# Frequency convolution with swapped halves, chunk borders on all four quarters of the array, issued per group one stage after its affine

## The edit

The host swaps the upper and lower 64 features in the third and fourth chunk of every four, in the data and in all weights by feature, and swaps them back in the output. A group's convolution is then, for each of two banks: chunks 0 and 4 (bank 0) and 1 and 5 (bank 1) by one 128x128 weight, chunks 3 and 7 and chunks 2 and 6 by another, with 256 columns each; then the border taps, in two rounds of four 64x64 matmuls with 256 columns, each of the four on its own quarter of the array. Groups alternate between two pairs of banks (half of `pf`, and `py`). The convolution of group s - 2 is issued in stage s and waits for the first affine of the next group. The GELU, the residual addition and the gram follow by whole groups.

```diff
-        attn_ps, conv_ps = pf[:, 0], pf[:, 1]
+        attn_ps, conv_ps = pf[:, 0], [pf[:, 1], py[:, :, :]]
...
+        def by_bank(x, g, half):
+
+            group = x[:, GC * g:GC * (g + 1), 1:T + 1].rearrange("p (b c) t -> p c b t", c=4)
+            return group[:, half:4 - half:3 - 2 * half]
...
@@ -315,6 +318,8 @@
                                                     bias=bias[:, c:c + 1], scale=scale[:, c:c + 1])
                         if also is not None:
                             last = also(i)
+                        if lead is not None and i == 0:
+                            last.then_inc(lead, 1)
                     if part is None or i1 == GC:
                         last.then_inc(z_used, 1)
@@ -337,14 +342,15 @@
 
                     for s in range(NG + 2):
                         if s < NG:
-                            affine(lambda i: to[:, 1 + GC * s + i, 1:T + 1], it, 0, s, vec[:, G2], vec[:, B2])
-                        for j in (2 * s - 3, 2 * s - 2):
+                            affine(lambda i: to[:, 1 + GC * s + i, 1:T + 1], it, 0, s, vec[:, G2], vec[:, B2],
+                                   lead=lead_done if s else None)
+                        for j in (2 * s - 4, 2 * s - 3):
                             if 0 <= j < NH:
-                                act.wait_ge(conv_done, it * NH + (j + 1))
+                                act.wait_ge(conv_done, it * NG + (j // 2 + 1))
                                 if j >= 2:
                                     act.wait_ge(x2_done, it * NH + (j - 1))
-                                nc.scalar.activation(fo[:, j % 2, :], conv_ps[:, j % 2, :], ACT.Gelu_apprx_tanh,
-                                                     bias=cols[:, 0:1]).then_inc(fo_done, 1)
+                                nc.scalar.activation(fo[:, j % 2, :], conv_ps[j // 2 % 2][:, j % 2, :],
+                                                     ACT.Gelu_apprx_tanh, bias=cols[:, 0:1]).then_inc(fo_done, 1)
 
                     for s in range(NG):
@@ -584,11 +590,11 @@
                             if s >= 2:
                                 dve.wait_ge(z_used, zs(0, s - 2))
                             normalise(x, GC * s, s, rows_b)
-                        for j in (2 * (s - 1) - 3, 2 * (s - 1) - 2):
+                        for j in (2 * (s - 1) - 4, 2 * (s - 1) - 3):
                             if 0 <= j < NH:
                                 dve.wait_ge(fo_done, it * NH + (j + 1))
-                                xh = x[:, HC * j:HC * (j + 1), 1:T + 1]
-                                v.tensor_tensor(xh, xh, fo[:, j % 2].rearrange("p (c t) -> p c t", t=T),
+                                xh = by_bank(x, j // 2, j % 2)
+                                v.tensor_tensor(xh, xh, fo[:, j % 2].rearrange("p (c b t) -> p c b t", b=2, t=T),
                                                 ALU.add).then_inc(x2_done, 1)
@@ -753,6 +759,34 @@
 
                 attn(0)
 
+                def conv(it, g):
+
+                    if g < NG - 1:
+                        pe.wait_ge(lead_done, it * (NG - 1) + (g + 1))
+                    else:
+                        pe.wait_ge(z_used, it * (3 * ZS) + ZS)
+                    if g >= 2:
+                        pe.wait_ge(fo_done, it * NH + 2 * (g - 1))
+                    bank = [conv_ps[g % 2][:, half, :].rearrange("p (c b t) -> p c b t", b=2, t=T) for half in range(2)]
+                    upper, lower = slice(0, HID), slice(HID, P)
+
+                    def source(i):
+                        c = 1 + GC * g + i
+                        return to[:, c:c + 5:4, 1:T + 1]
+
+                    for kind in range(2):
+                        for half, i in enumerate((3, 2) if kind else (0, 1)):
+                            mm(bank[half][:, kind], conv_w[:, kind, :], source(i), start=kind == 0, stop=False,
+                               skip_group_check=True)
+                    for tap, parts in enumerate([
+                        ((0, upper, 0, upper, -1), (0, lower, 1, upper, 2), (1, upper, 0, lower, 0), (1, lower, 1, lower, 1)),
+                        ((0, upper, 1, upper, 4), (0, lower, 0, upper, 1), (1, upper, 1, lower, 3), (1, lower, 0, lower, 2)),
+                    ]):
+                        for half, outs, kind, ins, i in parts:
+                            last = mm(bank[half][outs, kind], conv_w[ins, 2, tap * HID:(tap + 1) * HID], source(i)[ins],
+                                      start=False, stop=tap == 1, skip_group_check=True)
+                    last.then_inc(conv_done, 1)
+
                 def tile(k, n, b):
                     it = layer * TILES + n
                     x = xt
@@ -775,23 +809,13 @@
                             attn(s)
                         if s == 1:
                             project_next(C_A[1])
-                        for j in (2 * s - 3, 2 * s - 2):
-                            if 0 <= j < NH:
-
-                                pe.wait_ge(z_used, it * (3 * ZS) + min(HC * (j + 1) // GC + 2, ZS))
-                                if j >= 2:
-                                    pe.wait_ge(fo_done, it * NH + (j - 1))
-                                c = 1 + HC * j
-                                mm(conv_ps[:, j % 2, :], w_main[:, :], to[:, c:c + HC, 1:T + 1], start=True, stop=False)
-                                mm(conv_ps[0:HID, j % 2, :], w_edge[HID:P, :], to[HID:P, c - 1:c + HC - 1, 1:T + 1],
-                                   start=False, stop=True)
-                                mm(conv_ps[HID:P, j % 2, :], w_edge[0:HID, :], to[0:HID, c + 1:c + HC + 1, 1:T + 1],
-                                   start=False, stop=True).then_inc(conv_done, 1)
-                        for j in (2 * (s - 2) - 3, 2 * (s - 2) - 2):
+                        if 2 <= s < NG + 2:
+                            conv(it, s - 2)
+                        for j in (2 * (s - 2) - 4, 2 * (s - 2) - 3):
                             if 0 <= j < NH:
                                 pe.wait_ge(x2_done, it * NH + (j + 1))
-                                for c in range(HC * j, HC * (j + 1)):
-                                    last = gram(pg, 0, x, c, c == 0, c == CH - 1)
+                                for i in (0, 4, 3, 7) if j % 2 == 0 else (1, 5, 2, 6):
+                                    last = gram(pg, 0, x, GC * (j // 2) + i, j == 0 and i == 0, j == NH - 1 and i == 6)
                     last.then_inc(gram_done, 1)
...
+    def swap(a, axis):
+        a = np.moveaxis(np.array(a), axis, 0).reshape(CH // 4, 4, 2, HID, -1)
+        a[:, 2:] = a[:, 2:, ::-1].copy()
+        return a
...
+        conv_w = np.stack([np.block([[taps[1], taps[0]], [taps[2], taps[1]]]),
+                           np.block([[taps[1], taps[2]], [taps[0], taps[1]]]),
+                           np.block([[taps[0], taps[2]], [taps[0], taps[2]]])], axis=1)
```

More of the change, by code:

```diff
@@ L82, in build @@
         w_down = sb("w_down", [P, 2, HID])
-        w_main = sb("w_main", [P, P])
-        w_edge = sb("w_edge", [P, HID])
+        conv_w = sb("conv_w", [P, 3, P])
         cols = sb("cols", [P, 8])
@@ L145, in build @@
         conv_done = sem("conv_done")
+        lead_done = sem("lead_done")
         fo_done = sem("fo_done")
@@ L155, in build @@
         x4_done = sem("x4_done")
+        def by_bank(x, g, half):
+            group = x[:, GC * g:GC * (g + 1), 1:T + 1].rearrange("p (b c) t -> p c b t", c=4)
+            return group[:, half:4 - half:3 - 2 * half]
         block = ctx.enter_context(nc.Block())
-        N_W_LOADS = 13
+        N_W_LOADS = 8
         N_CONSTS = 15
@@ L225, in _ @@
                     (vec[:, :, :], w["vecs"][:, 0:4]), (vecp[:, 0:W2 + 1], w["vecs"][:, 4:12]), (cols[:, :], w["cols"]),
-                    (w_main[0:HID, 0:HID], w["freq_w"][1]), (w_main[HID:P, HID:P], w["freq_w"][1]),
-                    (w_main[HID:P, 0:HID], w["freq_w"][2]), (w_main[0:HID, HID:P], w["freq_w"][0]),
-                    (w_edge[HID:P, :], w["freq_w"][0]), (w_edge[0:HID, :], w["freq_w"][2]),
+                    (conv_w[:, :, :], w["conv_w"]),
                     (w_up[0:HID, :], w["ffn_w1"]), (w_up[HID:P, :], w["ffn_w1"]),
@@ L306, in halves, with affine @@
                 return [(0, HC, 1), (HC, GC, 2)] if s == 0 else [(0, GC, s + 2)]
-            def affine(dst, it, phase, s, scale, bias, also=None, part=None, slot=None):
+            def affine(dst, it, phase, s, scale, bias, also=None, part=None, slot=None, lead=None):
                 for i0, i1, count in halves(s) if part is None else [(*part, s + 2)]:
@@ L869, in dram, with features_last @@
         return nc.dram_tensor(name, a.shape, F32, kind="ExternalInput").ap()
-    x = np.asarray(inputs["x"]).reshape(BATCH, TPB, T, CH, P)
+    def swap(a, axis):
+        a = np.moveaxis(np.array(a), axis, 0).reshape(CH // 4, 4, 2, HID, -1)
+        a[:, 2:] = a[:, 2:, ::-1].copy()
+        return a
+    def features_last(a):
+        a = np.asarray(a)
```

(15 more changed lines are left out.)

## The computation

```python
def _forward(x, ...):                       # x is (4, 512, 128, 64); D = 128 * 64
    xn = layernorm(x.reshape(b, t, d), ln_attn_g, ln_attn_b)
    k, v, r = xn @ Wk, xn @ Wv, sigmoid(xn @ Wr)
    decay = exp(-exp(w_decay))
    states = scan(s = decay * s + (k * v)_t)     # over time, 64 states
    x = x + (r * states @ Wo).reshape(b, t, f, h)
    xn = layernorm(x.reshape(b, t, d), ln_freq_g, ln_freq_b).reshape(b, t, f, h)
    xc = swapaxes(xn, 2, 3).reshape(b * t, h, f)
    fo = conv(xc, freq_W, 'SAME')                # 3 taps over the 128 frequencies, 64 -> 64 channels
    x = x + gelu(fo + freq_b)
    xn = layernorm(x.reshape(b, t, d), ln_time_g, ln_time_b)
    to = causal_depthwise_conv(xn, time_W) + time_b      # 3 taps over time
    x = x + layernorm(to, time_ln_g, time_ln_b)
    mid = gelu(x @ ffn_W1 + ffn_b1)
    return x + (mid @ ffn_W2 + ffn_b2)
# two layers of this, one after the other, all float32
```

## The kernel as it stood

| what | value |
|---|---|
| time, median of 3 (range) | 6573.41 us (6569.29 to 6575.0) |
| profiled execution: its time, its span | 6569.18 us, 6567.1 us |
| TensorE (PE) busy | 5687.3 us, 87% |
| weight loads (PEld) busy | 3182.1 us, 48% |
| ScalarE (ACT) busy | 4446.9 us, 68% |
| VectorE (DVE) busy | 4315.7 us, 66% |
| GpSimd (POOL) busy | 697.8 us, 11% |
| mean granted TensorE clock | 0.952 of full speed |

### Profiler output for the unedited kernel

The page is one execution under the profiler, slowest core; times in us unless marked ns, Lnnn a source line. Parts: engine busy times, 40 slices in busy tenths (PEclk is TensorE's granted clock), DMA queues, the critical chain, the costliest instruction groups (busy, mean ns, idle before and its releaser), DMA issues.

```text
span 6567.1 us, 132361 instructions
## 1 busy us (share of the span) xinstructions
PE 5687.3 (87%) x49916; PEld 3182.1 (48%) x49916; DVE 4315.7 (66%) x7639; ACT 4446.9 (68%) x10040; POOL 697.8 (11%) x375
## 2 busy tenths in 40 slices
PE   7888888888898888898888888898888888888988
PEld 5445444545444555444464545444455444454444
DVE  3667666676667676666647676667676666766676
ACT  2776667776767776667727776767766677767676
POOL 0111100111101111101101111101111001111011
PEclk9999999999999999999999999999999999999999
DMA  4221222211222212222232212222212222112221
GB/s 134 78 59 51 60 72 71 78 52 52 66 66 77 69 48 61 63 72 78 85 89 77 70 48 64 60 71 78 61 51 61 69 72 78 52 53 65 69 74 40
DMA packets 306991, 442.40 MB, mean 67 GB/s; under 512 B 8352, under 2 KB 271008, under 8 KB 271264
## 3 DMA queue, kind: packets, MB, share of 16 engines
q1 hardware_dynamic: 306336, 433.62, 22.9%
HBM read 299.38 MB, written 134.22 MB: 66 GB/s over the span
## 4 chain that ended last, share of the span: by engine, by line
issue 80%; ACT 10%; DVE 5%; POOL 3%; PE 1%; POOLq 0%; DVEq 0%; ACTq 0%
ACT to L314 6%; ACT pf L354 4%; POOL z L292 2%; DVE z L606 2%; DVE to L617 1%; POOL stat L278 1%; DVE z L551 1%; DVE to L613 1%; PE py L834 0%; PE pf L824 0%; DVE z L558 0%; PE pg L706 0%; DVE rows L570 0%; ACT rows_b L357 0%; DVE diag L457 0%
## 5 line engine op out<-in xcount | busy, mean ns | idle before, releaser
L369 ACT ACTIVATE mid<-pf,cols 128x1024 f32<-128x1024 f32 x1024 | 1119.0, 1106 | 331.8 <-PE pf L824 314.6
L314 ACT ACTIVATE to<-z,vec 128x128 f32<-128x128 f32 x2048 | 816.9, 482 | 775.7 <-DVE z L558 775.7
L314 ACT ACTIVATE to<-z,tap 128x128 f32<-128x128 f32 x2048 | 987.1, 482 | 258.4 <-DVE z L558 203.2
L824 PE MATMUL pf<-xt,w_up 64*128 64x512 f32 x4096 | 1091.2, 627 | 77.1 <-ACT mid L369 77.1
L314 ACT ACTIVATE z<-z,vec 128x128 f32<-128x128 f32 x2048 | 836.6, 483 | 370.8 <-DVE z L558 366.4
L834 PE MATMUL py<-mid,w_down 128*64 128x512 f32 x4096 | 1001.6, 610 | 0.0
L696 PE MATMUL pa<-xa,w_proj 128*128 128x128 f32 x4352 | 948.0, 301 | 15.6 <-issue 9.8
L697 PE MATMUL pa<-xa,w_proj 128*128 128x128 f32 x4352 | 890.5, 288 | 0.0
L681 PE MATMUL pg<-to 128*64 128x65 f32 x4096 | 366.1, 256 | 507.4 <-DVE to L617 507.0
L785 PE MATMUL pf<-to,w_main 128*128 128x512 f32 x1024 | 588.8, 657 | 216.2 <-ACT mid L346 135.2
L696 PEld LDWEIGHTS pa<-xa,w_proj 128*128 128x128 f32 x4352 | 715.8, 205 | 79.6 <-issue 41.1
(11 more groups left out here) (120 smaller groups left out, 8339.9 us busy)
## 6 DMA issues: line engine op xcount, KB each, us to landing
xa<-x_dram SPq DMA_DIRECT2D x68, 1024.0 KB, 6.3
xa<-x_mid_dram SPq DMA_DIRECT2D x68, 1024.0 KB, 6.2
xt<-x_dram SPq DMA_DIRECT2D x64, 1024.0 KB, 6.3
x_mid_dram<-xt SPq DMA_DIRECT2D x64, 1024.0 KB, 5.1
xt<-x_mid_dram SPq DMA_DIRECT2D x64, 1024.0 KB, 6.3
out_dram<-xt SPq DMA_DIRECT2D x64, 1024.0 KB, 5.1
w_proj<-w_proj_dram SPq DMA_DIRECT2D x8, 2072.0 KB, 14.6
w_out<-w_out_dram SPq DMA_DIRECT2D x2, 2048.0 KB, 11.6
```

The source lines that it names most:

```text
L314: last = nc.scalar.activation(dst(i), z[:, s % 2 if slot is None else slot, i, :], ACT.Identity, bias=bias[:, c:c + 1], scale=scale[:, c:c ...
L369: nc.scalar.activation(mid[:, u % 4], pf[:, u % 2], ACT.Gelu_apprx_tanh, bias=cols[:, 1 + u % 2:2 + u % 2]).then_inc(mid_done, 1)
L824: last = mm(pf[:, u % 2, par, :], w_up[own, k * P:(k + 1) * P], xt[own, HC * j:HC * (j + 1), 1:T + 1], start=True, stop=True)
```

## Expected

TensorE's work was to bound a group, 5.35 us or 5.5 with handovers, DVE staying below. Savings of 9.3, about 4 and 0.5 us make 13.8 us over 32 tiles, 440 us: 6573 less 440 is 6133 us, range 6040 to 6280.

## Measured

| | before | after |
|---|---|---|
| time, median | 6571.35 us (6562.41 to 6575.0, 4 runs) | 6118.91 us (6117.97 to 6120.9, 4 runs) |
| span of the profiled execution | 6567.1 us | 6116.7 us |
| TensorE busy | 5687.3 us (87%) | 5368.6 us (88%) |
| DVE busy | 4315.7 us (66%) | 4305.0 us (70%) |
| mean granted TensorE clock | 0.952 | 0.949 |

The account below looks back on a forecast made before the run.

Parts of the forecast that it names:

- Border taps in half the time: In a group's convolution on TensorE, edge matmuls on four quarters at once need about 1.0 us instead of 2.0 us.
- quarters one by one: Quarter matmuls run singly on TensorE: convolution 6.4 us, group 8.6 us, kernel about 6750 us; slower given 0.04.
- The GELU wait goes: TensorE's wait for ScalarE's GELU, 1.89 us in the stage shown, should go with second banks and a first-affine wait.
- A group of 5.5 us: TensorE's 3.1 + 1.08 + 1.16 = 5.35 us, 5.5 with handovers, against 7.37; over five groups 9.3 us saved.
- A tail 4 us shorter: From last L581 to last residual addition, 16.5 us loses about 4: one convolution after the last affine, not three halves.
- The first stages: The first stages of a tile give perhaps 0.5 us.
- The sum: Groups 9.3 us, tail about 4 and first stages 0.5 make 13.8 us a tile, 440 us over 32 tiles.

## Afterwards

### Why the prediction was right

**The main cause.** Before the change a group of eight chunks took 7.37 us in the tile looked at and 7.05 us in most tiles, more than the 6.3 us of TensorE work in it, because the convolution waited for ScalarE twice: for affines of the next group, and for the GELU that empties the only pair of PSUM banks and comes after those affines. Its first matmuls in the kernel before, with the idle time in front of them behind the second bar:

```profile
L785 PE MATMUL pf<-to,w_main 128*128 128x512 f32 x1024 | 588.8, 657 | 216.2 <-ACT mid L346 135.2 <-ACT to L314 80.9
```

With the old matmuls in the new order and with the new waits, this idle time was 59.3 us, TensorE ran without a pause in most groups, 6.30 us each, and the kernel took 6371.1 us against 6570.3 for the kernel before in the same runs, 199 us less. Only then does TensorE's time set the group, and the border taps on all four quarters of the array, with full matmuls of 256 columns, take it to 5.12 us; that gave the other 252 us (6118.9 us). With the single pair of banks and the wait for all eight affines put back, the kernel with the four-quarter convolution took 6609.8 us, 0.6% more than before the change. So neither part is the whole gain by itself: the new order and waits are worth 199 us without the shorter convolution, and the shorter convolution, issued by whole groups, nothing without the new waits. What it would give in the old order by halves was not run.

**Border taps in half the time: right.** The prediction had 1.0 us for a group's border matmuls on four quarters; the trace has 1.03 us for 16 instructions, each pass about 64 ns. Its rival, quarters one by one, would have been over 4 us. Full matmuls were put at 2.12 us per group and took 1.92: as 256-column instructions they cost 0.94 ns a column where the 512-column ones cost 1.04.

**The GELU wait goes: right.** DVE's idle time in front of its attention additions fell from 421.4 to 53.3 us, and in front of its GELU additions from 258.5 to 184.9. Together that is 442 of the 452 us. Without the second pair of banks the kernel took 6480.2 us, with the wait for all affines 6562.6 us; each undoes most of the gain or all of it.

**A group of 5.5 us: too long.** It is 4.96 us. TensorE needs 5.12 and not 5.35 us (0.2 us from the full matmuls, the rest because the attention matmuls overlap their neighbours: 1.09 us from start to start, not the 1.16 of the row), and the 0.15 us added for handovers did not show, since the attention is ready when DVE comes. DVE's own 4.94 to 4.97 us is the length of the middle groups, and TensorE's 5.12 shows only in the last. Five groups gave 12.0 us, not 9.3.

**A tail 4 us shorter: wrong, it is 1.9 us.** The prediction had a single convolution follow the last affine, where three half convolutions did before. One does, but the step that failed is that it starts when the affines end. TensorE is a stage behind there and starts it 2.37 us later. Its timeline after the last attention, in the changed kernel, followed by ScalarE's last affines of the same tile:

```profile
2910.74 2.00 PE L779 MATMUL py<-to,conv_w 128*128 128x256 f32 x8
...
2914.78 0.49 PE L702 MATMUL pa<-xa,w_proj 128*128 128x128 f32 x2
...
2916.24 2.00 PE L779 MATMUL pf<-to,conv_w 128*128 128x256 f32 x8
2918.17 1.10 PE L786 MATMUL pf<-to,conv_w 64*64 64x256 f32 x16
...
2920.28 2.00 PE L779 MATMUL py<-to,conv_w 128*128 128x256 f32 x8
```

```profile
2914.72 3.19 ACT L317 ACTIVATE to<-z,vec 128x128 f32<-128x128 f32 x8 [0.80 <-DVE z L564]
```

The affines end at 2917.91, but the last convolution starts at 2920.28: the one before it and a gram are still ahead in program order, and so are 1.46 us of projections for the next tile (L702 and what follows it, from 2914.78 to 2916.24). No idle time stands in front of any of these rows. The tail is TensorE's queue now. Before the change TensorE had waited only 1.04 us for a GELU after the last affines, so there was little such waiting to win back. With the border matmuls left out it got 2.2 us shorter. The later issue itself costs here: with the old matmuls in the new order and with the new waits the tail was 18.11 us, 1.6 us longer than before the change, and the shorter convolution then took 3.5 us off it.

**The first stages: 0.5 us forecast, 1.66 us measured.** From the first to the third attention addition of a tile it was 9.22 us and is 7.56. TensorE issues no convolution between their attention matmuls any more; before, the third addition waited 1.57 us for its attention, and after, there is no wait.

**The sum.** 12.0 + 1.9 + 1.66 makes 15.5 us in the tiles compared, against 13.8 forecast, and 14.1 on average. The tile compared was a slow one before the change: most took 35.2 us over the five groups instead of 36.8. So it is partly luck that the 6133 us came within 14 us of 6118.9. The forecast took 2.1 us too much off the tail, 1.2 us too little off the first stages and 2.7 us too little off the groups; the 1.7 us that this leaves (15.5 less 13.8) nearly cancelled against a tile that was not typical.

### What to carry to other kernels

Before shortening the work of the busiest engine, look whether its stage is longer than that work: here 7.05 us in most tiles against 6.3, and a shorter convolution gained nothing until a second pair of banks and a wait for one producer instruction instead of eight had taken it out of the loop. When an engine runs one stage behind its producer, reckon the tail from its own queue, since the stages it is behind have to be drained. Once two engines are level (TensorE 5.12, DVE 4.95 us), more savings on one are worth little: 1.03 us less per group gave 0.41.

### What the runs showed of the hardware

A wait can cost more than its length. With the wait for all eight affines, TensorE idled 3.19 us, and the convolution after it ran at a mean granted clock of 0.63, part at 1.2 GHz, and took 4.58 instead of 2.95 us. Over the kernel the full matmuls into the bank pair behind these waits were busy 414.1 us against 268.1, beside 290 us of longer waiting. The kernel before paid it too, in some tiles. There, its timeline and the stretch around it show, after 1.75 us without work (and 0.92 us a group earlier), a full matmul of 1.68 us from start to start where 1.06 is usual:

```profile
3100.54 1.75 PE L785 MATMUL pf<-to,w_main 128*128 128x512 f32 x2 [1.75 <-ACT to L314]
3102.22 1.11 PE L786 MATMUL pf<-to,w_edge 64*64 64x512 f32 x1
```

```profile
3099.00:3104.50 5.50, 3.96 (x7) 0.97 (x8) 4.10 (x4) 3.83 (x10) 0.00 (x0) 0.69 0.19 54
3104.50:3109.00 4.50, 4.50 (x28) 1.66 (x26) 1.41 (x2) 2.57 (x6) 0.00 (x0) 1.00 0.00 0
```

Not every such wait has this price: in another group of the same tile, 1.89 us without work came before a full matmul of the usual 1.06 us. With the same matmuls in the new order and without most of these waits, TensorE's busy time fell from 5687.3 to 5630.1 us. Of these 57 us, 31 fall between the first attention addition and the last GELU addition of the tiles, so up to about 31 of the 199 us gained there may be clock; TensorE's idle time in the same stretches fell by 151 us. No run separates the clock from the wait before it. The Trainium skill, page "TensorE: Matmul & The Clock Gate", section "Why this matters for your kernels", advises against long gaps between bursts of matmuls in the middle of a kernel. The 3.19 us wait agrees; the slowdown after 1.75 us came after a shorter gap than the one it names, and there the measurement decides.

The page "TensorEngine Tiling (Array Packing)" of the Trainium skill, section Key Properties, says that a change of tiling mode drains TensorE. A group changes from full matmuls to quarters and back, and the rows show no idle time there. As an estimate, the 1.03 us of the border matmuls leave at most about 0.1 us for it: they are four passes on all four quarters, and if such a pass costs the 0.24 us of a full one, that is 0.96 us.
